# A graph network kernel: stores ahead of the dense pass, register loads moved, a shorter rstd chain, a candidate in PSUM

## The diff under test

All `x[target]` row stores are issued before the first dense pass, not three of them inside it. GpSimd's 25 register loads move from the last step boundary to the first. The rstd chain has ten operations in place of thirteen and runs within one tick in the dense norm, which so ends one tick earlier. The slots' candidate is kept in PSUM (`s_rhn` writes r, `s_pre` and tanh write the bank of the gates); the bias products of a half-slot are issued a tick later, right before its gate products, and wait for the add of the half-slot two before.

```diff
--- before.py
+++ after.py
@@ -47,8 +47,7 @@
 B_REST = (N - (B_TILES - 1) * 512) // 4
 LO = A_TILES * 8
 
-NEWTON = 3
-NEWTON_OPS = 4 + 3 * NEWTON
+NEWTON_OPS = 10
 GALL = GROUPS * STEPS
 PAIRS = (GROUPS + 1) // 2
 
@@ -58,7 +57,7 @@
 NOL = 4
 ROW_AT = 12
 ROW_STEP = 43
-XI_BEFORE = 46
+XI_BEFORE = GROUPS
 PAUSE = 8
 NORM_AT = 402
 
@@ -129,14 +128,13 @@
         src_node = sb("src_node", [P, TILES], I32)
         src_row = sb("src_row", [P, TILES], I32)
         var = sb("var", [P, 32])
-        vhalf = sb("vhalf", [P, 16])
         rstd = sb("rstd", [P, 16])
         nt1 = sb("nt1", [P, 16])
         nt2 = sb("nt2", [P, 16])
-        newton_b_tiles = (vhalf, rstd, nt1, nt2)
+        newton_b_tiles = (rstd, nt1, nt2)
         var_s = sb("var_s", [P, 16])
-        newton_s_tiles = tuple(sb(f"newton_s{i}", [P, 16]) for i in range(4))
-        rstd_s = newton_s_tiles[1]
+        newton_s_tiles = tuple(sb(f"newton_s{i}", [P, 16]) for i in range(3))
+        rstd_s = newton_s_tiles[0]
         need = sb("need", [P, GROUPS], I32)
 
 
@@ -349,7 +347,7 @@
 
             return TICK[tick] if 0 <= tick < len(TICK) else None
 
-        DENSE_TICKS = ND + 13
+        DENSE_TICKS = ND + 12
         TICKS = max(len(TICK) + 4, DENSE_TICKS, NORM_AT + 3 * PAIRS + 1)
 
         def center_at(tick):
@@ -552,7 +550,7 @@
                 if 4 <= tick < NB + 4:
                     store_dense(tick - 4)
 
-                q, due = divmod(tick - 13 - NB, 4)
+                q, due = divmod(tick - 12 - NB, 4)
                 if 0 <= q < B_TILES // 4 and due == 0:
                     if q >= 1:
                         for m in range(4 * (q - 1), 4 * q):
@@ -624,6 +622,10 @@
                 pool.wait_ge(S[f"xm_stored{b}"], 16 * (A_TILES // 2))
             for G in range(GALL):
                 t, g = G // GROUPS, G % GROUPS
+                if g == 0 and t == 1:
+                    pool.wait_ge(S["need_set"], 1)
+                    stored_by = [pool.value_load(need[P - 1:P, pair_groups(p)[-1]:pair_groups(p)[-1] + 1], min_val=1, max_val=B_TILES)
+                                 for p in range(PAIRS)]
                 if g == 0 and t >= 1:
                     for b in range(2):
                         pool.wait_ge(S[f"hc_stored{b}"], 16 * len(range(b, t * GROUPS, 2)))
@@ -637,9 +639,6 @@
                     if t == 3:
                         for b in range(NYB):
                             pool.wait_ge(d_stored[b], 16 * len(range(b, NB, NYB)))
-                        pool.wait_ge(S["need_set"], 1)
-                        stored_by = [pool.value_load(need[P - 1:P, pair_groups(p)[-1]:pair_groups(p)[-1] + 1], min_val=1, max_val=B_TILES)
-                                     for p in range(PAIRS)]
                 if G >= 3:
                     pool.wait_ge(S["msg_ready"], G - 2)
                 for u in range(GT):
@@ -792,8 +791,7 @@
 
             def bias_s(k):
                 if k >= 2:
-                    pe.wait_ge(S["rz_ready"], k - 1)
-                    pe.wait_ge(S["s_pre"], k - 1)
+                    pe.wait_ge(S["s_h"], k - 1)
                 for h in range(2):
                     nc.tensor.matmul(bank[1 + k % 2 * 2 + h], ones_bf[:, :], bias_rows[:, :], start=True, stop=False, skip_group_check=True)
 
@@ -847,6 +845,7 @@
                 if k is not None:
                     turn_slots(k)
                 if last is not None:
+                    bias_s(last)
                     gates_s(last)
                 if tick < ND:
                     gates_b(tick)
@@ -854,8 +853,6 @@
                     back_b(tick - 3)
                 if tick + 1 < ND:
                     turn_b(tick + 1)
-                if k is not None:
-                    bias_s(k)
 
         @block.scalar
         def _(act):
@@ -951,12 +948,12 @@
             def sigmoid_s(k):
                 act.wait_ge(S["sg_ready"], k + 1)
                 if k >= 2:
-                    act.wait_ge(S["s_h"], k - 1)
+                    act.wait_ge(S["s_gated"], k - 1)
                 nc.scalar.activation(v3(RZs[k % 2], 4), slot_gates[k % 2][:, :, 0:2 * HID], ACT.Sigmoid).then_inc(S["rz_ready"], 1)
 
             def tanh_s(k):
                 act.wait_ge(S["s_pre"], k + 1)
-                c = v3(RZs[k % 2], 4)[:, :, 0:HID]
+                c = slot_gates[k % 2][:, :, 2 * HID:3 * HID]
                 nc.scalar.activation(c, c, ACT.Tanh).then_inc(S["s_cand"], 1)
 
             def copy_turn_b(m):
@@ -1360,17 +1357,16 @@
                                              op0=ALU.mult, op1=ALU.add).then_inc(S["scanned"], 1)
 
             def cand_of(k):
-                return v3(RZs[k % 2], 4)[:, :, 0:HID]
+                return slot_gates[k % 2][:, :, 2 * HID:3 * HID]
 
             def s_rhn(k):
                 dve.wait_ge(S["rz_ready"], k + 1)
-                c = cand_of(k)
-                TT(c, slot_gates[k % 2][:, :, 2 * HID:3 * HID], c, ALU.mult).then_inc(S["s_rhn"], 1)
+                r = v3(RZs[k % 2], 4)[:, :, 0:HID]
+                TT(r, cand_of(k), r, ALU.mult).then_inc(S["s_rhn"], 1)
 
             def s_pre(k):
                 dve.wait_ge(S["s_rhn"], k + 1)
-                c = cand_of(k)
-                TT(c, c, slot_gates[k % 2][:, :, 3 * HID:4 * HID], ALU.add).then_inc(S["s_pre"], 1)
+                TT(cand_of(k), v3(RZs[k % 2], 4)[:, :, 0:HID], slot_gates[k % 2][:, :, 3 * HID:4 * HID], ALU.add).then_inc(S["s_pre"], 1)
 
             def s_diff(k):
                 G, b = k // 2, k % 2
@@ -1418,24 +1414,29 @@
 
             def newton(n, step_sem, done, full, stats, v, tiles, w):
 
-                hf, r, a, b = (q[:, 0:w] for q in tiles)
+
+                r, a, b = (q[:, 0:w] for q in tiles)
                 if n == 0:
                     dve.wait_ge(full, stats)
                     ins = TS(v, v, 1.0 / HID, EPS, ALU.mult, ALU.add)
                 else:
                     dve.wait_ge(step_sem, done + n)
                 if n == 1:
-                    ins = TS(hf, v, -0.5, None, ALU.mult)
+                    ins = TS(r.bitcast(I32), v.bitcast(I32), -0.5, float(0x5F1FFFF9), ALU.mult, ALU.add)
                 elif n == 2:
-                    ins = TS(a.bitcast(I32), v.bitcast(I32), 1, None, ALU.logical_shift_right)
-                elif n == 3:
-                    ins = TS(r.bitcast(I32), a.bitcast(I32), -1.0, float(0x5F3759DF), ALU.mult, ALU.add)
-                elif n > 3 and n % 3 == 1:
+                    ins = STT(out=a, in0=r, scalar=-0.703952253, in1=r, op0=ALU.mult, op1=ALU.mult)
+                elif n == 5:
                     ins = TT(a, r, r, ALU.mult)
-                elif n > 3 and n % 3 == 2:
-                    ins = TT(b, a, hf, ALU.mult)
-                elif n > 3:
-                    ins = STT(out=r, in0=b, scalar=1.5, in1=r, op0=ALU.add, op1=ALU.mult)
+                elif n == 3 or n == 6:
+                    ins = TT(b, a, v, ALU.mult)
+                elif n == 4:
+                    ins = STT(out=r, in0=b, scalar=0.703952253 * 2.38924456, in1=r, op0=ALU.add, op1=ALU.mult)
+                elif n == 7:
+                    ins = TS(a, b, 0.375, -1.25, ALU.mult, ALU.add)
+                elif n == 8:
+                    ins = TT(b, a, b, ALU.mult)
+                elif n == 9:
+                    ins = STT(out=r, in0=b, scalar=1.875, in1=r, op0=ALU.add, op1=ALU.mult)
                 ins.then_inc(step_sem, 1)
 
             def var_b(c):
@@ -1443,8 +1444,8 @@
                 nc.vector.tensor_reduce(var[:, c // 4 % 2 * 16 + c % 4 * 4:c // 4 % 2 * 16 + c % 4 * 4 + 4],
                                         v3(sq_b[(NB + c) % 2], 4), AX_X, ALU.add).then_inc(S["b_var"], 1)
 
-            def newton_b(q, ops):
-                for n in ops:
+            def newton_b(q):
+                for n in range(NEWTON_OPS):
                     newton(n, S["b_newton"], q * NEWTON_OPS, S["b_var"], 4 * q + 4, var[:, q % 2 * 16:q % 2 * 16 + 16], newton_b_tiles, 16)
 
             def scale_b(c):
@@ -1460,12 +1461,10 @@
                 if c >= 9 and (c - 9) // 4 < B_TILES // 4:
                     q, i = (c - 9) // 4, (c - 9) % 4
                     if i == 0:
-                        newton_b(q, range(0, 7))
-                    elif i == 1:
-                        newton_b(q, range(7, NEWTON_OPS))
-                    else:
-                        scale_b(4 * q + 2 * (i - 2))
-                        scale_b(4 * q + 2 * (i - 2) + 1)
+                        newton_b(q)
+                    elif i < 3:
+                        scale_b(4 * q + 2 * (i - 1))
+                        scale_b(4 * q + 2 * (i - 1) + 1)
 
 
             def y_of(g):
@@ -1528,7 +1527,7 @@
                     s_add(last2)
                 if last is not None:
                     s_rhn(last)
-                if NB <= tick < ND + 13:
+                if NB <= tick < ND + 12:
                     norm_b(tick - NB)
                 if tick >= NORM_AT:
                     norm_s(tick)
```

## What the kernel has to compute

```python
msg_base = relu(edge_attr @ W1.T + b1) @ W2.T + b2
for _ in range(4):
    agg = segment_sum(msg_base * h[j], i, num_segments=N)
    gi, gh = agg @ W_ih.T + b_ih, h @ W_hh.T + b_hh
    r = sigmoid(gi_r + gh_r); z = sigmoid(gi_z + gh_z)
    n = tanh(gi_n + r * gh_n)
    h = (1 - z) * n + z * h
out = layernorm(x + h)
```

## Where the time went without the edit

| what | value |
|---|---|
| time, median of 3 | 3936.54 us |
| profiled execution: time, span | 3944.74 us, 3942.9 us |
| busy, whole span: TensorE, VectorE, ScalarE, GpSimd | 81%, 84%, 57%, 72% |
| 1600 to 2000 us: TensorE, VectorE, GpSimd busy | 338.4, 348.2, 291.6 of 400 us |
| 3000 to 3200 us: TensorE, VectorE, GpSimd busy | 183.5, 192.1, 133.0 of 200 us |
| 3400 to 3600 us: TensorE, VectorE, GpSimd busy | 131.2, 183.7, 153.2 of 200 us |
| one tick near 2005 us: slots' add (L1394) starts, takes | 2007.76, 0.41 us |
| same tick: bias products (L798) start, take | 2008.53, 0.59 us |
| same tick: next slot's transposes (L790) start, take | 2008.96, 0.60 us |
| tick's operation with a PSUM operand (L1373), on SBUF alone (L1382) | 0.42, 0.41 us |
| waits of VectorE for gathered rows, 1200 to 2700 us (L1345, L1342) | 69.4 and 27.3 us |

### Its profile

One profiled execution on the slowest core, in us unless ns is written; L12 is line 12 of the kernel. 1 busy time (PEld: TensorE's weight loads), 2 busy tenths in 40 slices (PEclk: granted clock), 3 DMA queues, 4 the chain that ended last, 5 costly groups with the idle time before them and its releaser, 6 DMA issues. The chain is left out here.

```text
span 3942.9 us, 59584 instructions
## 1 busy us (share of the span) xinstructions
PE 3183.9 (81%) x15098; PEld 2238.9 (57%) x15249; DVE 3301.2 (84%) x8321; ACT 2251.9 (57%) x5147; POOL 2829.8 (72%) x2757
## 2 busy tenths in 40 slices
PE   5679749999978888888888888889799998766663
PEld 3432224444457666666666666667677776554552
DVE  7899927777779888888888888888799999989983
ACT  2210038888856666666666666666666666444442
POOL 7777737777667777577777577776576666777775
PEclk8779979999989999999999999999999999878786
DMA  7963597888856666556556555556455444333331
GB/s 99 126 83 48 71 146 230 243 242 236 236 134 150 145 143 140 139 143 149 146 145 145 133 146 146 145 145 153 117 132 130 130 131 132 99 111 112 109 103 55
DMA packets 714044, 548.80 MB, mean 139 GB/s; under 512 B 434422, under 2 KB 590673, under 8 KB 713711
## 3 DMA queue, kind: packets, MB, share of 16 engines
q1 hardware_dynamic: 625903, 444.35, 45.3%
q0 software_dynamic: 87808, 100.64, 13.1%
HBM read 328.56 MB, written 218.81 MB: 139 GB/s over the span
## 5 line engine op out<-in xcount | busy, mean ns | idle before, releaser
L594 POOL DMA_INDIRECT early<-table,src_row x1176 | 1226.5, 1043 | 514.6 <-issue 421.1
L804 PE MATMUL psum<-gate_w,early 128*128 128x256 f32 x3136 | 753.6, 384 | 0.0
L821 PE MATMUL psum<-dense,gate_pair 128*128 128x256 f32 x1960 | 544.6, 402 | 169.4 <-ACT dense L966 169.4
L804 PEld LDWEIGHTS psum<-gate_w,early 128*128 128x128 f32 x3136 | 575.7, 194 | 64.5
L594 POOL DMA_INDIRECT early<-xm,src_node x392 | 418.1, 1067 | 151.0 <-issue 118.9
L821 PEld LDWEIGHTS psum<-dense,gate_pair 128*128 128x128 f32 x1960 | 365.3, 195 | 278.0 <-ACT dense L966 235.5
L1357 DVE TENSOR_TENSOR_SCAN early<-early,psum 64x512 f32<-64x512 f32 x392 | 496.3, 1266 | 29.1 <-PE psum L790 26.8
L660 POOL DMA_INDIRECT out_dram<-msgb,rep_idx x392 | 413.3, 1054 | 147.9 <-issue 128.1
L594 POOL DMA_INDIRECT early<-edge_rows,edge_idx x392 | 379.0, 967 | 173.6 <-issue 159.2
L828 PE MATMUL psum<-dense,gate_pair 128*128 128x256 f32 x980 | 338.2, 429 | 202.6 <-DVE dense L1401 199.0
L594 POOL DMA_INDIRECT msgb<-x_dram,early x392 | 388.3, 991 | 119.4 <-issue 119.1
(11 more groups left out here) (193 smaller groups left out, 6859.6 us busy)
## 6 DMA issues: line engine op xcount, KB each, us to landing
dense<-table SPq DMA_DIRECT2D x487, 128.0 KB
early<-run_mask SPq DMA_DIRECT2D x196, 256.0 KB
table<-early SPq DMA_DIRECT2D x147, 256.0 KB, 2.2
early<-table SPq DMA_DIRECT2D x147, 256.0 KB, 4.5
table<-dense SPq DMA_DIRECT2D x146, 256.0 KB, 3.6
table<-dense SPq DMA_DIRECT2D x292, 128.0 KB
xm<-dense SPq DMA_DIRECT2D x98, 260.0 KB, 4.6
early<-slot_x SPq DMA_DIRECT2D x98, 256.0 KB, 3.8
```

The source lines that it names most:

```text
L594: pool.indirect_dma_start(out=o, out_offset=None, in_=rows, in_offset=bass.IndirectOffsetOnAxis(ap=idx, axis=0)).then_inc(s, 16)
L804: mm = nc.tensor.matmul(slot_gates[k % 2][:, u, :], X[k % 2][:, u * P:(u + 1) * P], gate_w[:, :], start=False, stop=(u == 3), skip_group_c ...
L821: mm = nc.tensor.matmul(bank[5][:, g * BW:(g + 1) * BW], gate_pair[:, g * P:(g + 1) * P], hTb[m % 3], start=True, stop=True)
```

## Forecast, written ahead of the run

VectorE was taken as saturated in the last message step and tail, gathers as pacing the first three steps, GpSimd's scatters as setting the end. Terms -8 - 18 - 18 + 3 = -41 us gave 3895 us, range 3878 to 3915.

## On the chip

Change in run time: -1.7%.

The changed kernel took 3871.47 us (median of 4 runs, 3869.55 to 3878.16) where the kernel before took 3938.1 us in the same session: a ratio of 0.9828, 95% interval 0.9814 to 0.9842, or 67 us less. That profiled execution of before took 3944.74 us, 6.6 us above the median, so the traces show some 5 us more than the timed runs.

What follows compares the result with a forecast made beforehand.

Steps and rivals of the forecast that it cites:

- the candidate in PSUM: In the slots, VectorE operations reading PSUM take about as long as on SBUF (0.42 and 0.41 us), so nothing gained.
- paced by gathers: The first three message steps are set by GpSimd's gathers and were said to stay unchanged.
- The bias products cause no stall: In the slots, their new wait ends at 2008.17, before the transposes ahead of it end (2009.56): no stall.
- GpSimd's register loads moved to its first pause: Loads of about 24 us leave the last step boundary for the first: 8 us saved there, perhaps 1 lost.
- The shorter rstd chain: Ten operations for thirteen save 0.7 us per chain: some 18 us before slots end, about 18 of scatter waits near the end.
- Stores ahead of the dense pass: At the first dense pass, first x loads and one table store slip about 3 us: up to 3 us lost.

## Review

### Why the prediction was right in direction and wrong in size

The forecast was 3895 us, 41 us less than before; the kernel lost 67 us (ratio 0.9828, interval 0.9814 to 0.9842). The sum had four terms.

**The step that failed: the candidate in PSUM was put down as "nothing", and the first three message steps, "paced by gathers", were said to stay.** VectorE's operations do take the same time with an operand in PSUM (0.41 to 0.43 us for each), and these steps are paced by GpSimd's gathers. But the gathers' length was taken as given, and it isn't: it depends on where VectorE reads its operands. While an operation of VectorE with both inputs in SBUF runs, a gather beside it can be held up; beside other operations it almost never is. In the eight traces of this case, 1824 of the 1856 gathers with no such operation beside their first 0.95 us took at most 0.97 us, and 2850 of the 2882 gathers over 1.0 us had one there. Moving the candidate made two of VectorE's operations per half-slot (the difference of state and candidate, and the add that ends the update) harmless. The mean gather of the first three steps fell from 1.067, 1.050, 1.046 us to 1.017, 1.014, 1.021 us, the steps by 42 us. **This is the main cause.** With the candidate in PSUM as the only change the kernel took 0.9823 of before, the gain of the whole. With everything changed but the candidate read from SBUF, it took 0.9938, and the gathers were back at 1.058, 1.049, 1.052 us. With a third operation of VectorE freed of its second SBUF input (the multiplication by z, which then reads the difference from PSUM) it took 0.9735, with gathers of 0.983, 0.984, 0.989 us.

How the hold-up adds up, from the records: 0.2 us after its start, half of the 1176 gathers of these steps (50%) met such an operation of VectorE before; they took 1.13 us on average, the others 0.98. After, 37% met one (1.12 and 0.96 us); with the third operation freed, 24% (1.10 and 0.95 us). The half-slot's add alone, in the same place, lengthened every gather that began 0.1 to 0.3 us after its start to 1.08 to 1.11 us with the candidate in SBUF (156 gathers of three kernels), and left it at 0.95 us with the candidate in PSUM (200 gathers of five). Two such operations in a row hurt more. Of 159 gathers that began 0.1 to 0.23 us ahead of a dense tile's add with the half-slot's add right behind it, 155 took 1.34 to 1.47 us; with the second add reading PSUM, all 30 took 0.95 us. The Trainium skill states a mechanism for this ("SBUF — State Buffer", section "Who interferes with whom"): a VectorE instruction with two SBUF inputs reads the second through an interface that it shares with GpSimd, and contends with GpSimd instructions that read SBUF. These traces agree: gathers of 1.08 to 1.11 us fall to 0.95 us when the second input of the add beside them is in PSUM. They show which operations hold GpSimd up; that it is this interface, no run here shows.

**The bias products cause no stall: right.** Moved a tick later alone they gave 0.9988 (0.9976 to 1.0000); put back in the changed kernel, 0.9837, the same as the whole change within its interval.

**GpSimd's register loads moved to its first pause, 8 us saved and perhaps 1 lost: right.** The last step boundary is 9.9 us shorter. GpSimd's first pause, where the loads now are, is 24.02 us against 23.74, so they are hidden. One reading behind it was off: the loads were put at about 24 us, the difference of two pauses, but in the trace of the kernel before they run from 2775.9 to 2790.6 us, 15 us; the rest of that pause is a longer wait for stores, which stays (33.13 us).

**The shorter rstd chain, 18 us before the slots end and 18 in the tail: right mechanism, too large.** One chain takes 2.02 us and not 2.80, a little better than assumed. The sum had put 28 dense chains of 0.7 us at 18 us, though that is 19.6; 24 of them begin in the last step, which makes 17. The last step lost 12.6 us, but the candidate has a share in it (5.0 us when it alone was moved, against the run with the bias products alone on the same chip). Without that share, in the kernel with all but the candidate changed, the last step is 9.1 us and the stretch after it 7.0 us shorter than with the bias products alone: 16 us where 36 were forecast. Why a chain in the last step gives back only half of what it saves, no run shows. The stretch after the last scan lost 13.2 us, not 18: GpSimd's waits for dense stores are gone as forecast (19.7 to 0.3 us), but the scatters, which then set the end, took 1.066 us on average and not 1.054, 392 of them 5 us more.

**Stores ahead of the dense pass, up to 3 us lost: right way, rather too small, and not settled.** The first segmented scan, which begins the message steps' slots, came 6.0 us later than before. On a second chip two kernels with the stores ahead reached it 3 to 6 us later than two with three stores inside the pass. On a third, with the three stores put back inside, it came 1.5 us earlier than in a kernel with the stores ahead, and the ratio was 0.9812 (0.9793 to 0.9830), which overlaps that of the whole change.

**The sum.** The four terms that were forecast add up to 6.0 - 9.9 - 12.6 - 13.2 = -30 us in the traces, where -41 was said; the missing term is -42.

What stays open is why the parts don't add up. Without the candidate's move the others are worth 24 us (0.9938); beside it, they are worth nothing that the intervals resolve (0.9828 against 0.9823, each within 0.0017). The traces show where it goes, not why. Against the candidate alone, the whole change has a last boundary, last step and tail that are 25 us shorter, but a first scan 15 us later (on another chip; the stores ahead explain only a part) and gather-bound steps that are 18 us longer (1540.1 against 1522.5 us): 37% of its gathers met an operation with two SBUF inputs, against 34%. The place of the bias products isn't the reason: with them put back the steps took 1535.5 us.

### What to carry to other kernels

Where GpSimd issues gathers or scatters back to back and sets the pace, look at the spread of its instructions' lengths, not only at their mean: here a floor of 0.95 us with a tail to 1.45 us, and now and then to 2.3 us, was time that another engine took from it. Then see which operands VectorE reads at those moments: an intermediate that can stay in PSUM may cost VectorE nothing and still shorten GpSimd's work. And a term priced only on the engine that executes it isn't priced yet, if another engine bounds the stretch.

### What the runs showed of the hardware that was not expected

- VectorE operations with two SBUF inputs lengthen GpSimd's indirect gathers: from 0.95 to 1.45 us beside two 128 x 256 adds in a row, and to 2.3 us in the few longest, beside a 128 x 512 product with more such operations behind it. A 128 x 256 f32 operation of VectorE takes 0.41 to 0.44 us either way, with a gather beside it or not, so nothing in VectorE's own rows tells of it.
- It depends on order and place: a gather that began 0.19 us ahead of a single such operation, followed by one that reads PSUM, took 0.95 us; with a second one right behind, gathers that began 0.1 to 0.23 us ahead took 1.34 to 1.47 us, and those that began 0.26 us ahead 0.95 us again.
- Freeing two operations per half-slot of their second SBUF input gave 42 us in the three gather-bound steps, freeing a third another 37 us.
